# Sigmoid attention on TensorE: scores over all 128 partitions with a half-zero q, values grouped by image half

## The chip, the cores and the metric

The kernel runs on one core of one Trainium2 chip. Its engines are TensorE (PE in the profile, its weight loads PEld), VectorE (DVE), ScalarE (ACT), GpSimd (POOL) and SyncE (SP); each works through its own queue, and they wait for one another by semaphores. The metric is the device time in microseconds of one whole execution, median of 3 runs.

## The reference

The input is x, f32 of shape (32, 64, 16, 16). The reference is a chain of layers with small weights: convolutions and feed-forward blocks with a windowed attention between them, a channel attention over groups with a whitening, a slice attention, an LSTM, a sigmoid attention, and a router with 16 experts, the later ones with layer norms (`_ln_t`) between them. The stage of this change is the sigmoid attention; `t` is tokens, (32 images, 256 positions, 64 channels), all f32:

```python
    def _L3_attn_ref(input, q_weight):
        query = jnp.einsum('bnd,de->bne', input, q_weight)
        att = jax.nn.sigmoid(jnp.einsum('bnd,bmd->bnm', query, input))
        value = jnp.einsum('bnm,bmd->bnd', att, input)
        return value
...
    t = t + _L2_attn_ref(_ln_t(t), L2_attn_W_x, ...)
    t = t + _L2_ffn_ref(_ln_t(t), L2_ffn_U_i, ...)
    t = t + _L3_attn_ref(_ln_t(t), L3_attn_q_weight)
    t = t + _L3_ffn_ref(_ln_t(t), L3_ffn_gate_w, ...)
```

Keys and values are both the input itself, and the scores go through a sigmoid with no sum over a row.

## The kernel before

x lies as 128 partitions by 4096 columns: partitions 0 to 63 hold the 64 channels of the first 16 images, partitions 64 to 127 those of the other 16, and each image has 256 columns. A tile is 512 columns (TW), so it holds four images, two in each half of the partitions (h = 0, 1), two in its columns (b = 0, 1); there are 8 tiles. One launch goes through the stages one after the other, each behind a barrier of all engines. Here it is the sigmoid attention stage, `sigmoid_attention_stage` (L1687 to L1857), whose tiles in the profile begin with `sg_`.

Each engine has its part of the stage written out in program order, and `run` strings the steps together: step t finishes tile t (attend) and begins tile t+1 (prepare). On TensorE a step is: `scores(0)` (L1749), the q matmul of the next tile (L1773), `scores(1)`, four transposes of the next tile of x (L1779), `values(0)` and `values(1)` (L1759). Scores of image (h, b) go to a PSUM bank of their own, in two matmuls of 128 keys each (q = 0, 1) with 64 channels to contract; `scores(b)` waits once and issues four matmuls, h = 0 and h = 1 in turn, on partitions 0 to 63 and 64 to 127. `values(b)` also waits once and issues four, h in turn: 128 keys to contract, 64 output channels, which go to partitions 0 to 63 or 64 to 127 of the output bank.

ScalarE applies the sigmoid to each of the four banks (L1802), copies q out of PSUM between the second and the third (L1810), and makes one f16 piece of the experts' weights a step (L1815). VectorE copies the transposed x (L1847), adds the result to the residual (L1851) and makes the weights' second f16 piece (L1854). GpSimd copies the next normed tile into place (L1732). At the start of the stage VectorE and TensorE work out a scale for those weights (L1824 to L1839, L1737, L1739); this chain stands ahead of the first q matmul in TensorE's queue and ahead of VectorE's first copy.

Of the kernel before, what the change touches and what calls it, by code (L numbers as in the profile page):

```python
# [20 lines left out]
ACT = mybir.ActivationFunctionType  # L21
# [5 lines left out]
P = 128  # L27
C = 64
# [3 lines left out]
HW = SIDE * SIDE  # L32
COLS = HB * HW
TW = 512
# [53 lines left out]
def tile_of(ap, t):  # L88
    return ap[:, bass.ds(t * TW, TW)]
# [1603 lines left out]
def sigmoid_attention_stage(nc, m):  # L1693
# [3 lines left out]
    with ExitStack() as c:  # L1697
        def sb(name, shape, dt=F32):
            return c.enter_context(nc.sbuf_tensor(f"sg_{name}", shape, dt))

        sem = c.enter_context(StageSemaphores(nc, "sg"))
        x = sb("x", [P, 2, TW])
        qs = sb("qs", [P, 2, TW])
        xt = sb("xt", [P, 2, TW])
        att = sb("att", [P, 4, TW])
        top = sb("top", [P, 4])
        wscale, ones = sb("wscale", [P, 1]), sb("ones", [1, P])
        names = ("warm x_ready q_done q_ready xt_done xt_ready s_done att_ready v_done out_ready "
                 "scale_step turned spread scale_ready wh_ready wl_ready").split()
        s = {n: sem(n) for n in names}  # L1710
        block = c.enter_context(nc.Block())
        bank = m.bank
        SB = (6, 7, 3, 2)
# [20 lines left out]
        @block.tensor  # L1734
        def _(pe):
            pe.wait_ge(s["scale_step"], 2)
            pe.transpose(bank[2][0:1, 0:P], top[:, 0:1], p["ident"]).then_inc(s["turned"], 1)  # L1737
            pe.wait_ge(s["scale_step"], 4)
            pe.matmul(bank[3][:, 0:1], ones[:], top[0:1, 2:3], start=True, stop=True).then_inc(s["spread"], 1)  # L1739

            def step(t, k, prepare, attend):
                u = t + 1

                def scores(b):
                    pe.wait_ge(s["att_ready"], 4 * t + 2 * b + 2)
                    for q in range(2):
                        for h in range(2):
                            r = slice(C * h, C * (h + 1))
                            mm = pe.matmul(bank[SB[2 * b + h]][:, q * HW:(q + 1) * HW],  # L1749
                                           x[r, k, (2 * b + q) * P:(2 * b + q + 1) * P],  # L1750
                                           qs[r, k, b * HW:(b + 1) * HW], start=True, stop=True)
                            if q:
                                mm.then_inc(s["s_done"], 1)

                def values(b):
                    pe.wait_ge(s["att_ready"], 4 * t + 2 * b + 6)
                    for q in range(2):
                        for h in range(2):
                            mm = pe.matmul(bank[k][C * h:C * (h + 1), b * HW:(b + 1) * HW],  # L1759
                                           xt[:, k, (2 * b + q) * P + C * h:(2 * b + q) * P + C * (h + 1)],  # L1760
                                           att[:, 2 * b + h, q * HW:(q + 1) * HW], start=(q == 0), stop=(q == 1),
                                           skip_group_check=True)
                            if q:
                                mm.then_inc(s["v_done"], 1)

                if attend:
                    pe.wait_ge(s["q_ready"], t + 2)
                    pe.wait_ge(s["scale_ready"], 1)
                    scores(0)
                if prepare:  # L1770
                    pe.wait_ge(s["x_ready"], u + 1)
                    pe.wait_ge(s["q_ready"], u + 1)
                    pe.matmul(bank[4][:], p["q_w"], x[:, 1 - k, :], start=True, stop=True).then_inc(s["q_done"], 1)  # L1773
                if attend:
                    scores(1)
                if prepare:
                    pe.wait_ge(s["xt_ready"], u + 1)
                    for q in range(4):
                        mm = pe.transpose(bank[5][:, q * P:(q + 1) * P], x[:, 1 - k, q * P:(q + 1) * P], p["ident"])  # L1779
                    mm.then_inc(s["xt_done"], 1)  # L1780
                if attend:
                    pe.wait_ge(s["xt_ready"], t + 2)
                    pe.wait_ge(s["out_ready"], t + 1)
                    values(0)
                    values(1)

            run(pe, step)

        @block.scalar
        def _(act):  # L1790
            act.sem_inc(s["q_ready"], 1)
            act.sem_inc(s["att_ready"], 4)
            act.activation(att[:, 0, 0:1], p["ident"][:, 0:1], ACT.Sigmoid).then_inc(s["warm"], 1)
            act.wait_ge(s["warm"], 1)

            def step(t, k, prepare, attend):
                u = t + 1

                def weights(n):
                    act.wait_ge(s["s_done"], 4 * t + n + 1)  # L1800
                    act.wait_ge(s["v_done"], 4 * t + n + 1 + 4)
                    act.activation(att[:, n, :], bank[SB[n]][:], ACT.Sigmoid).then_inc(s["att_ready"], 1)  # L1802

                if attend:
                    weights(0)
                    weights(1)
                if prepare:
                    act.wait_ge(s["q_done"], u + 1)
                    act.wait_ge(s["v_done"], 4 * u + 4)
                    act.activation(qs[:, 1 - k, :], bank[4][:], ACT.Copy).then_inc(s["q_ready"], 1)  # L1810
                if attend:
                    weights(2)
                    weights(3)
                    w = bass.ds(t * TW, TW)
                    act.activation(m.wh[:, w], m.w12[:, w], ACT.Copy, scale=wscale[:, 0:1]).then_inc(s["wh_ready"], 1)  # L1815

            act.wait_ge(s["scale_ready"], 1)
            run(act, step)

        @block.vector  # L1820
        def _(dve):
            dve.sem_inc(s["xt_ready"], 1)
            dve.sem_inc(s["out_ready"], 2)
            dve.memset(ones[:], 1.0).then_inc(s["scale_step"], 1)  # L1824
            dve.tensor_reduce(top[:, 0:1], m.wtop[:], AXX, ALU.max).then_inc(s["scale_step"], 1)
            dve.wait_ge(s["turned"], 1)
            dve.tensor_reduce(top[0:1, 1:2], bank[2][0:1, 0:P], AXX, ALU.max).then_inc(s["scale_step"], 1)
            dve.wait_ge(s["scale_step"], 3)
            dve.tensor_scalar(top[0:1, 2:3], top[0:1, 1:2], 1e-30, None, ALU.max).then_inc(s["scale_step"], 1)
            dve.wait_ge(s["spread"], 1)  # L1830
            dve.tensor_copy(wscale[:], bank[3][:, 0:1]).then_inc(s["scale_step"], 1)
            dve.wait_ge(s["scale_step"], 5)
            bits = wscale[:].bitcast(mybir.dt.int32)
            dve.tensor_scalar(bits, bits, 0x7F800000, None, ALU.bitwise_and).then_inc(s["scale_step"], 1)
            dve.wait_ge(s["scale_step"], 6)
            dve.tensor_scalar(m.unscale[:], wscale[:], 2.0 ** -12 / XSCALE, None, ALU.mult)
            dve.reciprocal(top[:, 3:4], wscale[:]).then_inc(s["scale_step"], 1)
            dve.wait_ge(s["scale_step"], 7)
            dve.tensor_scalar(wscale[:], top[:, 3:4], 2.0 ** 12, None, ALU.mult).then_inc(s["scale_ready"], 1)  # L1839
            dve.wait_ge(s["scale_ready"], 1)  # L1840

            def step(t, k, prepare, attend):
                u = t + 1
                if prepare:
                    dve.wait_ge(s["xt_done"], u + 1)
                    dve.wait_ge(s["v_done"], 4 * u + 4)
                    dve.tensor_copy(xt[:, 1 - k, :], bank[5][:]).then_inc(s["xt_ready"], 1)  # L1847
                if attend:
                    dve.wait_ge(s["v_done"], 4 * t + 4 + 8)
                    xa = tile_of(m.xa, t)  # L1850
                    dve.tensor_tensor(xa, bank[k][:], xa, ALU.add).then_inc(s["out_ready"], 1)  # L1851
                    w = bass.ds(t * TW, TW)
                    dve.wait_ge(s["wh_ready"], t + 1)
                    dve.scalar_tensor_tensor(m.wl[:, w], m.w12[:, w], wscale[:, 0:1], m.wh[:, w], ALU.mult,  # L1854
                                             ALU.subtract).then_inc(s["wl_ready"], 1)

            run(dve, step)  # L1857
# [520 lines left out]
```

## Time and profile before

| | |
|---|---|
| median of 3 runs | 1407.96 us (1407.78 to 1409.02) |
| the profiled execution | 1407.78 us, span 1406.0 us |
| TensorE matmul busy | 1060.5 us, 75% |
| VectorE busy | 908.4 us, 65% |
| ScalarE busy | 518.2 us, 37% |
| GpSimd busy | 244.2 us, 17% |
| mean granted TensorE clock | 0.771 of full speed |

The span is the time from the first to the last instruction of the profiled execution. Busy shares are means over all stages, of which the sigmoid attention takes some 50 us. A row of the trace for TensorE names its array form as rows*columns: 64*128 uses 64 of the 128 rows, 128*64 uses 64 of the 128 columns. An f32 matmul is written down as two records, a transpose as one; a record's duration includes its way through the array, so records that follow one another overlap, and what one costs is the distance from start to start.

### The profile page before, as it was taken

What the parts mean: (1) busy time and instruction counts of PE and PEld (TensorE: products, weight loads), DVE (VectorE), ACT (ScalarE), POOL (GpSimd) and SP (SyncE); (2) the same over time, 40 slices, a digit from 0 to 9 for tenths busy, and PEclk for the clock granted to TensorE, in tenths of its full rate; (3) what the DMA queues carried; (4) which work ended last, traced back from release to release, by engine and by line L of the source; (5) the groups of instructions that cost most, each with busy time, mean ns of one, the idle gap of its engine ahead of it and who ended that gap; (6) DMA issues with size and microseconds to landing.
All of it is one profiled execution on the core that took longest, in us unless ns stands there. A gap on an engine that the chain in (4) does not pass through costs nothing. (4 is left out here: it accounts for less than half of the span.)

```text
span 1406.0 us, 27451 instructions
## 1 busy us (share of the span) xinstructions
PE 1060.5 (75%) x9518; PEld 602.7 (43%) x9518; DVE 908.4 (65%) x2751; ACT 518.2 (37%) x1338; POOL 244.2 (17%) x359
## 2 busy tenths in 40 slices
PE   6778776867899756566666666666884799999996
PEld 2366643353455534444444444443444333333332
DVE  6676835845677565555555555555346588888885
ACT  3533432453334322222222222223450544445552
POOL 3104012000000000000000000000100155555555
PEclk9889987967899965555555555556995899999998
DMA  8000000000000000000000000000000675554550
GB/s 282 0 2 1 1 2 1 0 1 1 1 0 0 1 1 0 0 0 0 0 0 0 0 0 0 0 0 1 0 0 1 108 160 123 127 127 120 122 123 28
DMA packets 23058, 46.97 MB, mean 33 GB/s; under 512 B 1616, under 2 KB 5840, under 8 KB 22608
## 3 DMA queue, kind: packets, MB, share of 16 engines
q1 hardware_dynamic: 22992, 46.10, 13.8%
q8 instruction: 41, 0.67, 0.2%
q14 instruction: 25, 0.20, 0.1%
HBM read 43.47 MB, written 2.62 MB: 33 GB/s over the span
## 5 line engine op out<-in xcount | busy, mean ns | idle before, releaser
L1588 PE MATMUL wide<-ls_h,ls_v 128*128 128x16 f16 x2304 | 104.6, 177 | 171.9 <-DVE ls_h L1682 171.9
L2095 ACT ACTIVATE ex_gated<-wide,unscale 128x1024 f32<-128x1024 f32 x128 | 142.1, 1113 | 138.8 <-PE wide L2061 138.7
L1588 PEld LDWEIGHTS wide<-ls_h,ls_v 128*128 128x128 bf16 x2304 | 81.5, 105 | 240.9 <-DVE ls_h L1682 240.9
L2111 DVE TENSOR_TENSOR ex_hid<-wide,ex_gated 128x1024 f32<-128x1024 f32 x128 | 155.9, 1223 | 44.3 <-ACT ex_gated L2095 39.1
L2037 POOL TENSOR_TENSOR ex_acc<-ex_part,ex_acc 128x512 f32<-128x512 f32 x120 | 152.4, 1270 | 94.9 <-DVE ex_part L2127 80.4
L1608 ACT ACTIVATE ls_gates<-wide 128x32 f32<-128x32 f32 x256 | 50.4, 197 | 228.6 <-PE wide L1593 228.6
L1669 DVE SCALAR_TENSOR_TENSOR ls_ig<-ls_gates 128x16 f32<-128x16 f32 x256 | 53.1, 208 | 121.3 <-ACT ls_gates L1608 121.3
L2073 PE MATMUL wide<-ex_hid,w 128*64 128x512 f32 x512 | 116.7, 598 | 0.0
L2061 PE MATMUL wide<-xh,wh 64*128 64x512 f16 x512 | 98.8, 382 | 4.7 <-PEq L81 3.2
L2061 PE MATMUL wide<-xh,wl 64*128 64x512 f16 x512 | 98.1, 379 | 0.0
L2061 PE MATMUL wide<-xl,wh 64*128 64x512 f16 x512 | 98.0, 379 | 0.0
L1614 ACT ACTIVATE ls_tc<-ls_cell 128x16 f32<-128x16 f32 x256 | 55.1, 215 | 104.9 <-DVE ls_cell L1673 104.9
L2127 DVE SCALAR_TENSOR_TENSOR ex_part<-wide,unscale,ex_d 128x1024 f32<-128x1024 f32 x64 | 81.8, 1282 | 15.4 <-PE wide L2073 10.6
L1626 POOL TENSOR_TENSOR ls_hx<-ls_hs,ls_unscale 128x128 f32<-128x128 f32 x32 | 14.6, 455 | 424.4 <-DVE ls_hs L1683 424.4
L1593 PE MATMUL wide<-ls_h,ls_v 128*128 128x16 f16 x1536 | 83.7, 177 | 0.0
L1682 DVE TENSOR_TENSOR ls_h<-ls_og,ls_tc 128x16 f16<-128x16 f32 x256 | 45.0, 176 | 50.3 <-ACT ls_tc L1614 50.3
L2073 PEld LDWEIGHTS wide<-ex_hid,w 128*64 128x64 f32 x512 | 33.8, 136 | 68.8 <-issue 65.5
L186 PE MATMUL wide<-xpad,L_diag 128*128 (+1 forms) x96 | 47.7, 650 | 17.5 <-DVE L_diag L309 10.0
L1593 PEld LDWEIGHTS wide<-ls_h,ls_v 128*128 128x128 bf16 x1536 | 60.4, 106 | 0.0
L272 DVE SCALAR_TENSOR_TENSOR L_acc<-xpad,L_taps,L_acc 128x528 f32<-128x528 f32 x80 | 56.9, 784 | 4.8 <-ACT L_acc L226 4.7
L2061 PEld LDWEIGHTS wide<-xh,wh 64*128 64x128 f16 x512 | 25.2, 94 | 73.7 <-issue 28.5
L1686 DVE SCALAR_TENSOR_TENSOR ls_hc<-ls_hs,ls_cell 128x16 f32<-128x16 f32 x256 | 51.8, 202 | 0.0
(362 smaller groups left out, 1999.9 us busy)
## 6 DMA issues: line engine op xcount, KB each, us to landing
ex_d<-route SPq DMA_DIRECT2D x64, 512.0 KB, 7.9
par_attn<-in_attn SPq DMA_DIRECT2D x1, 2704.0 KB, 13.5
par_rest<-in_rest SPq DMA_DIRECT2D x1, 2139.0 KB, 17.9
L_xin<-in_x SPq DMA_DIRECT2D x8, 256.0 KB, 5.9
w<-in_w SPq DMA_DIRECT2D x1, 2048.0 KB, 22.4
out<-ex_acc SPq DMA_DIRECT2D x16, 128.0 KB, 4.6
w<-in_w SPq DMA_DIRECT2D x1, 512.0 KB, 23.2
route<-ro_dt SPq DMA_DIRECT2D x8, 64.0 KB, 1.7
```

The source lines that it names most:

```text
L272: dve.scalar_tensor_tensor(acc_rows(k), rows_of(t, q), taps[:, q:q + 1], acc_rows(k), ALU.mult, ALU.add).then_inc(tap_step, 1)
L1588: pe.matmul(ig[:, g, :] if g < 2 else o, vp[part][:, g, :], h1[:], start=False, stop=False, skip_group_check=True)
L1593: mm = pe.matmul(ig[:, g, :] if g < 2 else o, vp[part][:, g, :], h2[:], start=False, stop=(part == 1), skip_group_check=True)
L1614: act.activation(tc[:], cell[:], ACT.Tanh).then_inc(s["tc_ready"], 1)
L1669: dve.scalar_tensor_tensor(ig[:], gates[:, 0, :], 1.0, gates[:, 1, :], ALU.add, ALU.mult)\
L1686: dve.scalar_tensor_tensor(hc[:], h32, 1.0 / SC, cell[:], ALU.mult, ALU.mult)\
L2037: pool.tensor_tensor(acc[:, t % 2, :], part[:, (e // 2) % 2, e % 2, :], acc[:, t % 2, :] if e else tile_of(m.xa, t), ALU.add)\
L2061: mm = pe.matmul(pair_of_up(G, j)[:, h * TW:(h + 1) * TW], weight[r, (2 * e + w) * HID:(2 * e + w + 1) * HID], x[r, t % 2, :], start=(n == ...
L2073: mm = pe.matmul(pair_of_down(G, r)[C * h:C * (h + 1), n % 2 * TW:(n % 2 + 1) * TW], m.w3[:, n % E * C:(n % E + 1) * C], hid[:, n % (2 * G ...
L2095: act.activation(gated[:, n % 2, :], pair_of_up(n // GS, 2 * (n % GS))[:], ACT.Silu, scale=m.unscale[:, 0:1]).then_inc(s["gated_ready"], 1)
L2111: dve.tensor_tensor(hid[:, n % (2 * GS), :], pair_of_up(n // GS, 2 * (n % GS) + 1)[:], gated[:, n % 2, :], ALU.mult).then_inc(s["hid_ready ...
L2127: dve.scalar_tensor_tensor(part[:, r], pair_of_down(G, r)[:].rearrange("p (e n) -> p e n", e=2), m.unscale[:, 0:1], d[:, G % GT, 2 * r:2 * ...
```

## The change

The q buffer `qs` (512 columns for each of two tiles) becomes `qz` with a second axis for h: `qz[:, k, h]` holds q of half h on that half's 64 partitions and zeros on the others. VectorE clears it once at the start, and ScalarE waits for that. ScalarE's copy of q becomes two copies of 64 partitions each, and the count of `q_ready` doubles. A score matmul now has all 128 partitions of x as its stationary operand and `qz[:, k, h]` as the moving one, so the zeros cancel the other half's channels. `scores` and `values` now take one image n = 2h + b at a time, with a wait for each, so the order of matmuls is by h first and then by b, instead of h in turn.

```diff
--- before.py
+++ after.py
@@ -1700,12 +1700,12 @@
 
         sem = c.enter_context(StageSemaphores(nc, "sg"))
         x = sb("x", [P, 2, TW])
-        qs = sb("qs", [P, 2, TW])
+        qz = sb("qz", [P, 2, 2, TW])
         xt = sb("xt", [P, 2, TW])
         att = sb("att", [P, 4, TW])
         top = sb("top", [P, 4])
         wscale, ones = sb("wscale", [P, 1]), sb("ones", [1, P])
-        names = ("warm x_ready q_done q_ready xt_done xt_ready s_done att_ready v_done out_ready "
+        names = ("zeroed warm x_ready q_done q_ready xt_done xt_ready s_done att_ready v_done out_ready "
                  "scale_step turned spread scale_ready wh_ready wl_ready").split()
         s = {n: sem(n) for n in names}
         block = c.enter_context(nc.Block())
@@ -1741,38 +1741,36 @@
             def step(t, k, prepare, attend):
                 u = t + 1
 
-                def scores(b):
-                    pe.wait_ge(s["att_ready"], 4 * t + 2 * b + 2)
+                def scores(n):
+                    h, b = n // 2, n % 2
+                    pe.wait_ge(s["att_ready"], 4 * t + n + 1)
                     for q in range(2):
-                        for h in range(2):
-                            r = slice(C * h, C * (h + 1))
-                            mm = pe.matmul(bank[SB[2 * b + h]][:, q * HW:(q + 1) * HW],
-                                           x[r, k, (2 * b + q) * P:(2 * b + q + 1) * P],
-                                           qs[r, k, b * HW:(b + 1) * HW], start=True, stop=True)
-                            if q:
-                                mm.then_inc(s["s_done"], 1)
-
-                def values(b):
-                    pe.wait_ge(s["att_ready"], 4 * t + 2 * b + 6)
+                        mm = pe.matmul(bank[SB[n]][:, q * HW:(q + 1) * HW],
+                                       x[:, k, (2 * b + q) * P:(2 * b + q + 1) * P],
+                                       qz[:, k, h, b * HW:(b + 1) * HW], start=True, stop=True)
+                    mm.then_inc(s["s_done"], 1)
+
+                def values(n):
+                    h, b = n // 2, n % 2
+                    pe.wait_ge(s["att_ready"], 4 * t + n + 5)
                     for q in range(2):
-                        for h in range(2):
-                            mm = pe.matmul(bank[k][C * h:C * (h + 1), b * HW:(b + 1) * HW],
-                                           xt[:, k, (2 * b + q) * P + C * h:(2 * b + q) * P + C * (h + 1)],
-                                           att[:, 2 * b + h, q * HW:(q + 1) * HW], start=(q == 0), stop=(q == 1),
-                                           skip_group_check=True)
-                            if q:
-                                mm.then_inc(s["v_done"], 1)
+                        mm = pe.matmul(bank[k][C * h:C * (h + 1), b * HW:(b + 1) * HW],
+                                       xt[:, k, (2 * b + q) * P + C * h:(2 * b + q) * P + C * (h + 1)],
+                                       att[:, n, q * HW:(q + 1) * HW], start=(q == 0), stop=(q == 1))
+                    mm.then_inc(s["v_done"], 1)
 
                 if attend:
-                    pe.wait_ge(s["q_ready"], t + 2)
+                    pe.wait_ge(s["q_ready"], 2 * t + 3)
                     pe.wait_ge(s["scale_ready"], 1)
                     scores(0)
+                    scores(1)
                 if prepare:
                     pe.wait_ge(s["x_ready"], u + 1)
-                    pe.wait_ge(s["q_ready"], u + 1)
+                    pe.wait_ge(s["q_ready"], 2 * u + 1)
                     pe.matmul(bank[4][:], p["q_w"], x[:, 1 - k, :], start=True, stop=True).then_inc(s["q_done"], 1)
                 if attend:
-                    scores(1)
+                    scores(2)
+                    scores(3)
                 if prepare:
                     pe.wait_ge(s["xt_ready"], u + 1)
                     for q in range(4):
@@ -1781,8 +1779,8 @@
                 if attend:
                     pe.wait_ge(s["xt_ready"], t + 2)
                     pe.wait_ge(s["out_ready"], t + 1)
-                    values(0)
-                    values(1)
+                    for n in range(4):
+                        values(n)
 
             run(pe, step)
 
@@ -1792,6 +1790,7 @@
             act.sem_inc(s["att_ready"], 4)
             act.activation(att[:, 0, 0:1], p["ident"][:, 0:1], ACT.Sigmoid).then_inc(s["warm"], 1)
             act.wait_ge(s["warm"], 1)
+            act.wait_ge(s["zeroed"], 1)
 
             def step(t, k, prepare, attend):
                 u = t + 1
@@ -1807,7 +1806,9 @@
                 if prepare:
                     act.wait_ge(s["q_done"], u + 1)
                     act.wait_ge(s["v_done"], 4 * u + 4)
-                    act.activation(qs[:, 1 - k, :], bank[4][:], ACT.Copy).then_inc(s["q_ready"], 1)
+                    for h in range(2):
+                        r = slice(C * h, C * (h + 1))
+                        act.activation(qz[r, 1 - k, h, :], bank[4][r, :], ACT.Copy).then_inc(s["q_ready"], 1)
                 if attend:
                     weights(2)
                     weights(3)
@@ -1821,6 +1822,7 @@
         def _(dve):
             dve.sem_inc(s["xt_ready"], 1)
             dve.sem_inc(s["out_ready"], 2)
+            dve.memset(qz[:], 0.0).then_inc(s["zeroed"], 1)
             dve.memset(ones[:], 1.0).then_inc(s["scale_step"], 1)
             dve.tensor_reduce(top[:, 0:1], m.wtop[:], AXX, ALU.max).then_inc(s["scale_step"], 1)
             dve.wait_ge(s["turned"], 1)
```

On TensorE, one step of the loop before. L1749 are scores, L1773 the q matmul, L1779 transposes, L1759 values; wide0 to wide3 are pairs of PSUM banks, and REGISTER_ALU and ISA rows belong to waits:

```order
L1745 ISA
L1749 MATMUL wide3<-sg_qs,sg_x 128x256 x4
L1773 MATMUL wide2<-sg_x,par_rest 128x512
L1745 REGISTER_ALU
L1749 MATMUL wide1<-sg_qs,sg_x 128x256 x4
L1779 MATMUL wide2<-par_conv0,sg_x 128x128 x4
L1783 REGISTER_ALU
L1756 REGISTER_ALU
L1759 MATMUL wide0<-sg_att,sg_xt 64x256 x4
L1756 REGISTER_ALU
L1759 MATMUL wide0<-sg_att,sg_xt 64x256 x4
```

The same step after the change, up to the second image's values; L1748 are scores, L1770 the q matmul, L1777 transposes, L1757 values:

```order
L1748 MATMUL wide3<-sg_qz,sg_x 128x256 x2
L1768 REGISTER_ALU
L1769 ISA
L1770 MATMUL wide2<-sg_x,par_rest 128x512
L1746 REGISTER_ALU
L1748 MATMUL wide1<-sg_qz,sg_x 128x256 x2
L1746 REGISTER_ALU
L1748 MATMUL wide1<-sg_qz,sg_x 128x256 x2
L1777 MATMUL wide2<-par_conv0,sg_x 128x128 x4
L1755 REGISTER_ALU
L1757 MATMUL wide0<-sg_att,sg_xt 64x256 x2
L1755 REGISTER_ALU
```

The kinds of work keep their places. Each call of four matmuls in which the halves alternated has become two calls of two matmuls of one half, with a wait between them.

On VectorE, the start of the stage before (`sg_top` and `sg_wscale` are the steps of the weights' scale):

```order
L1820 UNCONDITIONAL_BRANCH
L1824 MEMSET sg_ones 1x128
L1825 TENSOR_REDUCE sg_top<-wtop 128x1
L1827 TENSOR_REDUCE sg_top<-wide1 1x1
L1829 TENSOR_SCALAR sg_top<-sg_top 1x1
```

And after:

```order
L1821 UNCONDITIONAL_BRANCH
L1825 MEMSET sg_qz 128x2048
L1826 MEMSET sg_ones 1x128
L1827 TENSOR_REDUCE sg_top<-wtop 128x1
L1829 TENSOR_REDUCE sg_top<-wide1 1x1
```

The clear of `qz` stands ahead of the whole chain.

## Rows read from the trace of the kernel before

**Rows 1.** The page's table of engines: busy us, share of the span, instructions.

```profile
PE 1060.5 (75%) x9518; PEld 602.7 (43%) x9518; DVE 908.4 (65%) x2751; ACT 518.2 (37%) x1338; POOL 244.2 (17%) x359
```

**Rows 2.** Busy time by stretches of the stage, with TensorE's granted clock (PEclk).

```profile
core 0: us, PE busy (x) PEld busy (x) DVE busy (x) ACT busy (x) POOL busy (x), PEclk, DMA share, GB/s
...
987.50:990.80 3.30, 0.90 (x4) 0.59 (x4) 1.22 (x6) 1.49 (x2) 1.16 (x2) 0.50 0.00 0
990.80:994.29 3.49, 3.43 (x9) 1.88 (x10) 1.17 (x6) 0.60 (x1) 0.00 (x0) 0.50 0.00 0
994.29:999.66 5.37, 5.37 (x39) 2.85 (x35) 0.91 (x2) 3.37 (x6) 0.00 (x0) 1.00 0.00 0
999.66:1035.90 36.24, 35.89 (x246) 20.37 (x244) 13.61 (x20) 21.36 (x39) 3.68 (x6) 1.00 0.00 0
```

**Rows 3.** Timeline of one step: start us, us, engine, line, operation, form, count.

```profile
1014.73 1.95 PE L1759 MATMUL wide<-sg_att,sg_xt 128*64 128x256 f32 x16
...
1016.61 1.13 PE L1749 MATMUL wide<-sg_qs,sg_x 64*128 64x256 f32 x8
...
1016.88 0.61 POOL L1732 COPY sg_x<-xpad 128x512 f32 x1 [5.04 <-PE wide L1759]
...
1017.67 1.12 PE L1773 MATMUL wide<-sg_x,par_rest 128*128 128x512 f32 x2
...
1018.73 1.13 PE L1749 MATMUL wide<-sg_qs,sg_x 64*128 64x256 f32 x8
...
1019.79 0.66 PE L1779 MATMUL wide<-par_conv,sg_x 128*128 128x128 f32 x4
...
1020.38 0.44 PE L1759 MATMUL wide<-sg_att,sg_xt 128*64 128x256 f32 x2
```

**Rows 4.** Line 1749 in one call of scores: ns min/median/max, first and last start.

```profile
L1749 PE MATMUL wide<-sg_qs,sg_x x8: 376/376/480, 1016.6 to 1017.4; 64*128 64x256 f32 x8
```

**Rows 5.** Timeline of TensorE in the slice attention stage.

```profile
384.36 1.89 PE L1320 MATMUL wide<-sl_ex,sl_bm 128*128 128x256 f32 x8
386.09 0.60 PE L1281 MATMUL wide<-par_conv,sl_xps 128*128 128x128 f32 x4
386.52 1.02 PE L1294 MATMUL wide<-sl_xps,par_rest 128*128 128x512 f32 x2
387.38 0.60 PE L1309 MATMUL wide<-par_conv,sl_ex 128*128 128x128 f32 x4
```

**Rows 6.** Line 1320 in the same stretch: its weight loads.

```profile
L1320 PEld LDWEIGHTS wide<-sl_ex,sl_bm x8: 190/190/191, 383.9 to 385.7; 128*128 128x128 f32 x8
```

**Rows 7.** Timeline of TensorE around a matmul of 16 array columns.

```profile
396.36 1.88 PE L1288 MATMUL wide<-sl_xps,par_rest 128*16 128x512 f32 x4 [0.34 <-ACT sl_inv L1395]
398.16 1.13 PE L1294 MATMUL wide<-sl_xps,par_rest 128*128 128x512 f32 x2
```

**Rows 8.** Timeline of the last step; brackets hold idle time before and its releaser.

```profile
1033.55 2.00 PE L1749 MATMUL wide<-sg_qs,sg_x 64*128 64x256 f32 x16
...
1035.94 1.97 PE L1759 MATMUL wide<-sg_att,sg_xt 128*64 128x256 f32 x16 [0.40 <-ACT sg_att L1802]
...
1037.99 0.69 DVE L1851 TENSOR_TENSOR xa<-wide,xa 128x512 f32<-128x512 f32 x1 [2.94 <-PE wide L1759]
```

**Rows 9.** Single lines elsewhere, for prices: ns min/median/max.

```profile
L1910 ACT ACTIVATE ro_dt<-wide x8: 586/586/587, 1094.6 to 1099.6; 32x512 f32<-32x512 f32 x8
...
L1405 DVE MEMSET sl_temp<- x1: 485/485/485, 352.1 to 352.1; 128x512 f32 x1
...
L398 POOL MEMSET att_xw<- x1: 1804/1804/1804, 61.9 to 61.9; 128x2048 f32 x1
```

**Rows 10.** Timeline of the start of the stage.

```profile
989.11 0.17 DVE L1824 MEMSET sg_ones<- 1x128 f32 x1 [1.00 <-PEq L81]
...
990.79 2.07 PE L1773 MATMUL wide<-sg_x,par_rest 128*128 128x512 f32 x2
...
993.04 0.60 ACT L1810 ACTIVATE sg_qs<-wide 128x512 f32<-128x512 f32 x1 [2.57 <-PE wide L1773]
...
993.77 0.72 PE L1749 MATMUL wide<-sg_qs,sg_x 64*128 64x256 f32 x2
```

## What the change will do

> **What bounds the kernel now.** I read the table of engines first: TensorE is busy 75% of the span [rows 1], an average over stages that have little in common. The diff touches only the sigmoid attention stage, so I cut that stage into stretches by time [rows 2]. It runs from about 989 to 1040 us of 1406.0. In its steady part, 999.66 to 1035.90, TensorE works 35.89 of 36.24 us at the full clock (1.00), ScalarE 21.36, VectorE 13.61, GpSimd 3.68. Here TensorE alone sets the pace, and nothing else is near it.
>
> The timeline of one step, a tile of 512 columns, shows its order on TensorE [rows 3]: values, a call of scores, the q matmul of the next tile, a second call of scores, four transposes, values again. A step lasts 1020.38 - 1014.73 = 5.65 us. The trace writes two records for each f32 matmul and one for a transpose, so 16 score and 16 value records stand for 8 and 8 matmuls.
>
> The point to see is how long a record keeps the array. The eight score records of one call last 376 ns or more each [rows 4], yet all eight are over in 1017.67 - 1016.61 = 1.06 us. The slice attention stage has records of the same 256 columns and the same f32 type on the whole array, 128 rows by 128 columns: eight take 386.09 - 384.36 = 1.73 us [rows 5], 0.216 each. 1.06 us cannot hold eight of those. Score records use 64 of the 128 rows (form 64*128), h=0 and h=1 in turn, and value records 64 of the 128 columns (128*64), again in turn; so two run side by side in each slot of 0.216 us. Values agree: 16 records in 1.88 us, where single file would need 3.46.
>
> **What a step is made of.** By slots: 4+4 for scores and 8 for values, 16 x 0.216 = 3.46. The q matmul costs 0.86 where it follows work of its own form (387.38 - 386.52), four transposes 0.43 (386.52 - 386.09) [rows 5]. Together 4.75. The other 5.65 - 4.75 = 0.90 us goes to five changes of array form (values to scores, to q, to scores, to transposes, to values), 0.18 each. It shows at single places: q takes 1.06 between scores [rows 3] and its like 0.86 in rows 5.
>
> **What the change does to a step.** Scores: the stationary operand becomes x over all 128 partitions, and q stands in a buffer whose other half is zero. That is the same number of matmuls, 8, but each takes all rows, so none can have a neighbour: 16 records x 0.216 = 3.46 instead of 1.73. Values: the matmuls are the same, but both of n=0 and both of n=1 now use columns 0 to 63 and then n=2 and n=3 columns 64 to 127, with a wait ahead of each n. Neighbours in the queue want the same columns, so I count single file too: 3.46 instead of 1.73. Against that, scores, q and transposes all get the form 128*128, so three of the five form changes go: 3 x 0.18 = 0.54 back. Net 1.73 + 1.73 - 0.54 = +2.92 us, a step of 8.57. Does a matmul of few columns in single file take just its slot? The nearest row is a form 128*16 with 512 moving columns: four records from 396.36 to 398.16 [rows 7], 1.80 us, that is 4 x 0.43 and part of a form change, so yes.
>
> There are 8 tiles. In the last one TensorE waits 0.40 us for ScalarE between scores and values; from its first score record to VectorE's add it is 1037.99 - 1033.55 = 4.44 [rows 8]. Afterwards 32 slots (6.91), two form changes (0.36) and 0.2 until the last record is out give 7.47, +3.0, as any other step. So 8 x 2.92 = +23.4 us.
>
> The ScalarE copy of q becomes two copies of 64 partitions by 512. A ScalarE operation on 32 partitions by 512 takes 586 ns [rows 9], the copy of 128 partitions 0.60 us [rows 10], so half the partitions save nothing and one copy is added per tile. In the loop TensorE covers it: ScalarE has 21.36 us of work in 36.24 [rows 2], or 3.3 a step, and would have 3.9 of 8.57. It is uncovered once, at the start, where the first scores follow the q copy (993.04, 0.60 long, scores at 993.77 [rows 10]): +0.6 us; without cover it would be 0.6 in every step, 4.8.
>
> VectorE's clear of 128x2048 stands ahead of the chain that TensorE waits for at the start (reduce, transpose, reduce, spread, then the first q matmul). A clear of 512 took 485 ns [rows 9], the one of 128 takes 0.17 us [rows 10]: 0.82 ns an element, so 0.17 + 1920 x 0.82 = 1.75. Bounds: 0.49 (the 512 row itself) and 1.94 (four of it); GpSimd's clear of this very size took 1804 ns [rows 9]. The stage begins behind a barrier and nothing hides it: +1.8 us. The added wait in ScalarE's queue (for the clear) and the doubled q count are met long before, except for the copy just counted. GpSimd's copy of the next tile ends 1016.88 + 0.61 = 1017.49, 0.9 us into a step [rows 3]; q comes 1.9 us into one afterwards, so that wait only relaxes. Buffers grow, no transfer moves: this stretch has no DMA [rows 2].
>
> The clock is 0.50 (1.2 GHz) from 987.50 on, while TensorE works 0.90 of 3.30 us, and stays there to 994.29, while it works 3.43 of 3.49; then it is 1.00 [rows 2]. The rise comes 3.5 us after the first q matmul, at 990.79 [rows 10]. If it keeps that distance nothing is lost; if it comes later, the first eight full-array score records at half clock cost 1.73 us more. I take +0.5 and keep 0 to 1.7.
>
> **Sum.** 23.4 + 0.6 + 1.8 + 0.5 = +26.3 us. The profiled execution took 1407.78 us around its span of 1406.0, and is 0.2 below the median of 1407.96. 1407.8 + 26.3 = 1434.1; I say 1434.
>
> **A rule against the trace.** In rows 5 a record starts every 0.216 us though each loads its own weights, for 190 ns by the records of the loads [rows 6]; they load behind the stream. The Trainium skill, "TensorE: Matmul & The Clock Gate", Part 3 (packing small matmuls), says that a weight load overlaps with matmuls in flight only where its row group differs, which matmuls over all rows cannot offer. By that rule each new record would bare its load, the first rival below; the trace disagrees in rows 5.
>
> The five changes of form cost 0.18 us each as counted from rows 3 and 5. The Trainium skill, "TensorEngine Tiling", Key Properties, says that a change of tiling mode drains the engine; by that rule the change could only gain, and it does gain its 0.54 a step.
>
> **Rivals.**
> *Bare weight loads.* The new matmuls could behave as the q matmul does behind scores, whose two records take 0.2 us more than in rows 5: 0.1 for each of 16 score records, 0.05 for each of 16 value records with half the weight columns. That is +2.4 a step, less 0.15 already counted: 8 x 2.25 = +18, so 1452. For it: q in rows 3. Against it: the eight records of rows 5 and the four of rows 7. 5%.
> *Values stay packed.* If only the end of n=1 ran beside the start of n=2, a slot a step goes, -1.7 us, which my range takes in. If TensorE paired all of them across the waits, only scores would lose: 26.3 - 8 x 1.73 = 12.5, so 1420. For it: nothing in the rows but that values are packed today. Against it: the first four matmuls all want one column half. 6%.
> *Faster.* If pairing gained nothing, and records that overlap were only written down so, a record alone would cost 0.108; scores and values would stay at 3.46 together and the saved form changes would be left: 8 x -0.54 + 2.4 at the start = -1.9, so 1406. It decides once a full record takes under (3.46 + 0.54 - 0.3) / 32 = 0.116 us. Rows 5 show 0.216 at this width. 2%.
>
> **How the numbers follow.** My forecast has 87%. Its own range is 1431 to 1437: the clear (0.5 to 1.9), the clock (0 to 1.7), the one slot (-1.7), and a microsecond or so either way for later rises of the clock, shifted by 26 us. For the tails I open it to 1430 to 1439. Under 0.2%, 2.8 us, this kernel's time can't be told from no change. Faster 2% (the last rival), within 0.2% 1%, slower 97%.
>
> **What would show it.** Right: score records of form 128*128, 16 in 3.46 us; value records in single file, no two starting together; q 0.86 and transposes 0.43 long between scores; a step near 8.57; TensorE still without gaps; a 128x2048 clear of about 1.8 us and the first q near 992.6; ScalarE at 3.9 of 8.57. Wrong: pairs among the value records (a step near 6.8), score records 0.3 apart (a step near 10.8), TensorE waiting in the loop for q copies, or a stage that keeps its length.

## The result: slower, by five microseconds less than forecast

| | before | changed |
|---|---|---|
| median of 4 runs | 1408.39 us (1407.78 to 1409.02) | 1431.39 us (1426.37 to 1431.62) |
| ratio | | 1.0152, 95% interval 1.0131 to 1.0174 |
| the profiled execution | 1407.78 us, span 1406.0 | 1435.47 us, span 1433.7 |
| one step of the stage | 5.65 us | 7.74 us |
| stage, ScalarE's table load to the next stage's | 51.15 us | 72.66 us |
| first q matmul behind the table load | 1.81 us | 3.95 us |

The ratio is +21.4 us (18.4 to 24.5). The forecast was +26.3, with 1430 to 1439 as its range; 1.0152 times the median of 1407.96 shown with the profile is 1429.4, just below that range. (The median of the changed kernel alone, 1431.39, lies in it; the ratio is used because executions of either kernel scatter by several us, as the experiments show.) The sign and the stage were right, and the size was too large by some 5 us in 26.

The page of the changed kernel, its table of engines, against [rows 1]:

```profile
PE 1084.8 (76%) x9518; PEld 628.6 (44%) x9518; DVE 912.1 (64%) x2752; ACT 524.7 (37%) x1346; POOL 244.5 (17%) x359
```

TensorE has the same 9518 records and is busy 24 us longer; VectorE has one instruction more (the clear), ScalarE eight (the second q copies), nothing else.

The timeline of TensorE over one step of the changed kernel, against [rows 3]; columns are start us, us, engine, line, operation, form, count:

```profile
1031.19 2.86 PE L1757 MATMUL wide<-sg_att,sg_xt 128*64 128x256 f32 x16
1033.98 1.99 PE L1748 MATMUL wide<-sg_qz,sg_x 128*128 128x256 f32 x8
1035.81 1.02 PE L1770 MATMUL wide<-sg_x,par_rest 128*128 128x512 f32 x2
1036.67 1.89 PE L1748 MATMUL wide<-sg_qz,sg_x 128*128 128x256 f32 x8
1038.40 0.60 PE L1777 MATMUL wide<-par_conv,sg_x 128*128 128x128 f32 x4
1038.93 0.43 PE L1757 MATMUL wide<-sg_att,sg_xt 128*64 128x256 f32 x1
```

Scores are in single file over all rows: eight records in 1036.67 to 1038.40, 1.73 us, 0.216 each. The q matmul takes 0.86 instead of 1.06 and the transposes 0.53 instead of 0.59, as form changes have gone. But the values take 1033.98 - 1031.19 = 2.79 us, where single file is 3.46 plus a change of form and the old order took 1.88. How that is, the weight loads of those values show (the same stretch in three parts; columns are us, busy us and number of weight loads in it, clock, DMA share, GB/s):

```profile
1031.19:1032.10 0.91, 0.60 (x5) 1.00 0.00 0
1032.10:1033.00 0.90, 0.72 (x8) 1.00 0.00 0
1033.02:1033.98 0.96, 0.41 (x3) 1.00 0.00 0
```

Nearly equal parts of 0.9 us hold 5, 8 and 3 loads. Single file would need four parts of this length. Read in program order, the four records of n=0 run alone (the fifth load is already n=1's first), then the four of n=1 run beside the four of n=2, and n=3's four run alone: 12 slots, not 16. So n=2's first matmul starts, at 1032.11, while three records of n=1 that stand ahead of it in the queue have still to start, the next at 1032.32.

Two views of the start of the stage follow. The timeline, against [rows 10], with idle time and releaser in brackets:

```profile
993.23 1.28 ACT L1791 ACT_TABLE_LOAD   x1 [5.85 <-PEq L81]
...
993.78 1.76 DVE L1825 MEMSET sg_qz<- 128x2048 f32 x1 [1.41 <-PEq L81]
...
997.18 2.07 PE L1770 MATMUL wide<-sg_x,par_rest 128*128 128x512 f32 x2
...
999.46 1.21 ACT L1811 ACTIVATE sg_qz<-wide 64x512 f32<-64x512 f32 x2 [4.73 <-PE wide L1770]
...
1000.80 3.77 PE L1748 MATMUL wide<-sg_qz,sg_x 128*128 128x256 f32 x8 [0.69 <-ACT sg_qz L1811]
```

The clear took 1.76 us against 1.75 forecast, and stands 0.55 us behind the table load where the small clear stood 0.13 behind it before, so it delays the first q by 2.14. The two q copies take 1.21 for 0.60. Busy time by stretches, against [rows 2] (columns as there):

```profile
991.70:997.18 5.48, 0.88 (x3) 0.58 (x3) 3.01 (x7) 1.49 (x2) 1.16 (x2) 0.50 0.00 0
997.18:1005.40 8.22, 7.53 (x17) 4.72 (x17) 1.38 (x6) 2.38 (x4) 0.00 (x0) 0.50 0.00 0
...
1010.77:1057.19 46.42, 46.42 (x229) 33.41 (x228) 12.26 (x18) 24.42 (x42) 3.68 (x6) 1.00 0.00 0
```

In this execution the clock rose 8.2 us after the first q, not 3.5, so that the first step was partly done at 1.2 GHz. In the loop TensorE is busy 46.42 of 46.42 us at the full clock: it is still the only bound. The last step, against [rows 8], takes 1063.74 - 1057.19 = 6.55 us from its first score record to VectorE's add, instead of 4.44:

```profile
1057.19 3.72 PE L1748 MATMUL wide<-sg_qz,sg_x 128*128 128x256 f32 x16
1060.84 2.86 PE L1757 MATMUL wide<-sg_att,sg_xt 128*64 128x256 f32 x16
...
1063.74 0.69 DVE L1853 TENSOR_TENSOR xa<-wide,xa 128x512 f32<-128x512 f32 x1 [5.09 <-PE wide L1757]
```

### The profile page after: what moved, and what is told of

It is laid out like the page before. It is cut to its first block and busy times, and to the rows that moved or that the text cites. A ratio compares the mean times of both kernels' runs of the same rounds, so it can differ in the third digit from the quotient of the medians.

```text
span 1433.7 us, 27490 instructions
## 1 busy us (share of the span) xinstructions
PE 1084.8 (76%) x9518; PEld 628.6 (44%) x9518; DVE 912.1 (64%) x2752; ACT 524.7 (37%) x1346; POOL 244.5 (17%) x359
```

## The experiments

Executions of one kernel differ more than the first four showed: in the later runs the kernel before ranged from 1402.75 to 1417.86. Ratios below are each against the kernel before on the same chip, with their 95% interval; for kernels with a single execution only the steps and the stage are given. At the full clock a step repeats to 0.01 us in each trace, the last one aside, so the step is the measure of the mechanism.

| kernel | step us | stage us | first q / first scores behind table load | ratio |
|---|---|---|---|---|
| before, twice | 5.65 | 51.15, 52.23 | 1.81 / 4.80 | |
| changed, twice | 7.74 | 72.66, 70.43 | 3.95 / 7.58 | 1.0156 (1.0106 to 1.0207) |
| changed, values in turn | 6.82 | 64.88 | 3.96 / 7.58 | 1.0095 (1.0064 to 1.0127) |
| changed, values 0, 2, 1, 3 | 6.87 | 65.28 | 3.95 / 7.57 | |
| changed, one wait for values | 8.14 | 76.34 | 3.96 / 7.58 | |
| before, values by column half | 6.56 | 59.12 | 1.81 / 4.80 | 1.0047 (1.0028 to 1.0065) |
| values in turn, scores on half rows | 7.36 | 73.09 | 3.95 / 7.57 | |
| the same, q behind all scores | 6.26 | 63.78 | 3.95 / 7.57 | |
| changed, clear behind the chain | 7.74 | 69.14 | 1.81 / 6.29 | 1.0151 (1.0096 to 1.0206) |
| before, clear added | 5.65 | 53.91 | 3.95 / 6.94 | 1.0027 (0.9997 to 1.0057) |
| before, q behind all scores | 5.30 | 49.88 | 1.80 / 4.80 | 0.9968 (0.9939 to 0.9997) |
| the same, first q early | 5.30 | 49.66 | 0.89 / 4.56 | 0.9989 (0.9962 to 1.0017) |

### Values back in turn

```diff
-                    for n in range(4):
-                        values(n)
+                    values(0)
+                    values(1)
```

with `values(b)` as before the change (h in turn inside q, one wait for each b), and ScalarE's wait for the earlier values made one count for all four images.

> The changed kernel with the values matmuls back in their old order, both halves of the columns in turn, one wait for each pair of images. Theory A (a matmul runs beside the one before it only where the two want different halves of the array; the changed order leaves 12 slots of 0.216 us for the 16 value records): values take 8 slots again, 1.88 us instead of 2.79, the step 7.74 - 0.86 = 6.87 us, the whole 8 x 0.86 = 6.9 us less than the changed kernel, about 1424.5. Theory B (value records cost what they cost because of the four waits, not their order): two waits fewer give at most 0.2 us a step, 1430. Scores must stay at 16 records in 3.46 us under both.

Step 6.82, 0.91 less than the changed kernel; ratio 1.0095 against the changed kernel's 1.0152 and 1.0156. TensorE's timeline in this kernel:

```profile
1013.74 1.95 PE L1758 MATMUL wide<-sg_att,sg_xt 128*64 128x256 f32 x16
1015.62 1.99 PE L1748 MATMUL wide<-sg_qz,sg_x 128*128 128x256 f32 x8
1017.45 1.02 PE L1773 MATMUL wide<-sg_x,par_rest 128*128 128x512 f32 x2
```

Sixteen value records in 1.88 us, while scores keep 1.83 for eight. Theory A holds, theory B is out. So of the changed kernel's +2.09 a step, 0.91 is the order of the values and 1.17 what scores cost with their form changes.

### Values by column half in the kernel before

```diff
-                    values(0)
-                    values(1)
+                    for n in range(4):
+                        values(n)
```

Here, too, `values(n)` takes one image with a wait of its own (for that image's sigmoid, which in this kernel come in another order), and ScalarE waits for all four earlier values.

> The kernel before with nothing changed but the order of the values matmuls (both images of columns 0 to 63, then both of columns 64 to 127, each with its wait). Scores on half the rows as before, no clear, one q copy. Theory A: 12 slots instead of 8, step 5.65 + 0.86 = 6.51 us, whole 1408.4 + 8 x 0.86 = 1415.3, and the clock at the stage's start rises where it did before. Theory B (the pulled-forward half depends on scores being over all rows, and here the values go single file as first predicted): step 7.38, whole 1422.

Step 6.56, +0.91, with scores untouched, and +0.5% on the whole. The same 0.91 from both sides: the values' order costs this whatever form the scores have, and 12 slots are not an effect of full-row scores. 0.91 is a little more than four slots of 0.216 (0.86).

### Values in the order 0, 2, 1, 3

```diff
-                    for n in range(4):
+                    for n in (0, 2, 1, 3):
```

The counts of the waits follow the new order, and ScalarE waits for all four earlier values.

> The changed kernel with the four calls of values in the order n = 0, 2, 1, 3, so that the halves change every two matmuls (four records) instead of every four matmuls (eight records). Theory A with a look-ahead of about four records: each call of four records runs beside the next, 8 slots, values 1.9 us, step 6.87, whole near 1424.5. Theory C (TensorE can start only the very next matmul beside the running one): runs of two still leave single files, the pairs being only at the borders, so 12 or more slots, values 2.7 us or longer, step 7.6 or more.

Step 6.87, 0.05 more than fully in turn; theory C falls. The timeline:

```profile
1015.24 2.00 PE L1757 MATMUL wide<-sg_att,sg_xt 128*64 128x256 f32 x16
1017.17 1.99 PE L1748 MATMUL wide<-sg_qz,sg_x 128*128 128x256 f32 x8
```

1.93 us for 16 records though four in a row want the same half. With runs of four records (two f32 matmuls) of one half, 0.05 us is all that is lost; runs of eight leave four alone at each end.

### One wait ahead of all values

```diff
-                    pe.wait_ge(s["att_ready"], 4 * t + n + 5)
+                    if n == 0:
+                        pe.wait_ge(s["att_ready"], 4 * t + 8)
```

> The changed kernel with one wait for all four sigmoid results ahead of the values instead of four waits; the order of the matmuls stays 0, 1, 2, 3. Theory A (a limit of the look-ahead, some four records): values keep their 12 slots and 2.79 us, plus up to 0.4 us of waiting ahead of them. Theory D (the waits between the calls hold the second half's matmuls back): without them the second half starts with the first, 8 slots, 1.9 us, step about 7.0.

```profile
1017.36 2.86 PE L1758 MATMUL wide<-sg_att,sg_xt 128*64 128x256 f32 x16 [0.34 <-ACT sg_att L1802]
1020.15 1.13 PE L1748 MATMUL wide<-sg_qz,sg_x 128*128 128x256 f32 x4
```

Values take 1020.15 - 1017.36 = 2.79 us, as with four waits, and 0.34 of waiting stands ahead of them: step 8.14. The waits between the calls do not hold the second half back; theory D falls. Against a single wait, the four of the change were worth 0.4 us a step; the two waits of the values in turn do as well, as TensorE is busy in all 6.82 us of that step.

### Scores on half the rows in the changed order

```diff
-                                       x[:, k, (2 * b + q) * P:(2 * b + q + 1) * P],
-                                       qz[:, k, h, b * HW:(b + 1) * HW], start=True, stop=True)
+                                       x[C * h:C * (h + 1), k, (2 * b + q) * P:(2 * b + q + 1) * P],
+                                       qz[C * h:C * (h + 1), k, h, b * HW:(b + 1) * HW], start=True, stop=True)
```

on top of the values in turn.

> The kernel with values in turn, and its score matmuls cut back to 64 rows (form 64*128), but in the changed order: both images of rows 0 to 63, then the q matmul, then both of rows 64 to 127. Theory A (neighbours in the queue must want different parts of the array; with q between the halves there are none): single file, 16 slots though each matmul uses half the rows, and all five form changes are back: step 6.82 + 0.54 = 7.36 us. Theory B (the narrow form alone is what lets them pair): 8 slots, step 5.65.

```profile
1016.22 1.99 PE L1748 MATMUL wide<-sg_qz,sg_x 64*128 64x256 f32 x8
1018.14 1.13 PE L1773 MATMUL wide<-sg_x,par_rest 128*128 128x512 f32 x2
1019.20 1.99 PE L1748 MATMUL wide<-sg_qz,sg_x 64*128 64x256 f32 x8
```

Eight half-row records still take 1.92 us, where the same form took 1.06 in [rows 3]. Step 7.36, as theory A said. A narrow form earns nothing by itself here; what counts is that a neighbour wants the other half.

### The same with q behind all four score calls

The four score calls stand together ahead of q (and ScalarE's four sigmoids ahead of its q copy).

> As the kernel before it, but with q and the transposes behind all four score calls, so that the eight records of rows 0 to 63 stand directly ahead of the eight of rows 64 to 127. If the look-ahead of four records that the values showed holds for row halves too: 12 slots, scores 2.7 us, three form changes, step about 6.2 us. If row halves can't be looked ahead to across a wait: 16 slots, step about 7.0. If they pair fully: step 5.3.

```profile
1012.48 2.96 PE L1748 MATMUL wide<-sg_qz,sg_x 64*128 64x256 f32 x16
1015.37 1.13 PE L1773 MATMUL wide<-sg_x,par_rest 128*128 128x512 f32 x2
```

16 records in 2.89 us, 12 slots and the changes of form at both ends; step 6.26. The weight loads in three parts of this stretch:

```profile
1012.47:1013.44 0.97, 0.85 (x5) 1.00 0.00 0
1013.44:1014.40 0.96, 0.92 (x8) 1.00 0.00 0
1014.43:1015.30 0.87, 0.55 (x3) 1.00 0.00 0
```

5, 8 and 3, as with the values. The look-ahead of four records holds for halves of the rows as for halves of the columns. The scores of each image go to a PSUM bank of their own and all values of a tile to one bank, so the bank does not set it. Nor does a span of time: in the first step of this kernel the clock was still at half, a record cost twice as much, and the parts, twice as long, hold the same numbers of loads:

```profile
994.98:996.84 1.86, 1.50 (x5) 0.50 0.00 0
996.84:998.70 1.86, 1.69 (x8) 0.50 0.00 0
998.72:1000.56 1.84, 1.00 (x3) 0.50 0.00 0
```

All matmuls here are f32 with 256 moving columns, so whether four records or two matmuls are the measure, and what holds for other sizes, was not tried.

### The clear alone, and the clear moved

The clear added to the kernel before, of a buffer nothing reads:

```diff
+            dve.memset(blank[:], 0.0)
             dve.memset(ones[:], 1.0).then_inc(s["scale_step"], 1)
```

> The kernel before with one instruction added, a clear of 128x2048 on VectorE (of a buffer that nothing reads) at the head of its part of the stage. Theory A: the first q matmul starts 1.8 to 2.2 us later in the stage, steps stay 5.65, the stage is 53.1 to 55 us (the upper end where the clock rises later too), the whole +2 to +4 us. Theory B: hidden, within 0.5 us of before.

The first q starts 3.95 us behind the table load instead of 1.81, so +2.14 as in the changed kernel, and the stage is 53.91. The whole, 1.0027, can't be told from no change. In the changed kernel the clear was moved behind the chain instead:

```diff
-            dve.memset(qz[:], 0.0).then_inc(s["zeroed"], 1)
...
             dve.tensor_scalar(wscale[:], top[:, 3:4], 2.0 ** 12, None, ALU.mult).then_inc(s["scale_ready"], 1)
+            dve.memset(qz[:], 0.0).then_inc(s["zeroed"], 1)
```

> The changed kernel with the clear moved behind the scale chain on VectorE, so that it runs beside the q matmul and the transposes. Theory A (the clear delays the chain by its whole length because nothing covers it): the first q matmul starts 1.8 us after the table load's start as in the kernel before, instead of 3.95; ScalarE's q copy then waits about 0.5 us for the clear; net 1.3 to 1.8 us less than the changed kernel, plus up to 2 us if the clock rises earlier relative to the work. Theory B (the barrier or the table load sets the start, not the clear): no change.

```profile
989.88 2.08 PE L1770 MATMUL wide<-sg_x,par_rest 128*128 128x512 f32 x2
...
991.16 1.76 DVE L1841 MEMSET sg_qz<- 128x2048 f32 x1 [0.38 <-issue]
...
993.01 1.21 ACT L1811 ACTIVATE sg_qz<-wide 64x512 f32<-64x512 f32 x2 [3.45 <-DVE sg_qz L1841]
```

The first q is back at 1.81, and then the q copy waits for the clear: it starts 3.13 us after the first q, where it is 2.25 in [rows 10], so it waits some 0.9 us and not the 0.5 expected. The first scores start 6.29 behind the table load, 1.3 less than 7.58, which is theory A's lower end. In this trace and in the second one of the changed kernel (below) the clock rises equally late, 3.5 us after the first q, and the stages, 69.14 and 70.43, differ by the same 1.3. In the time of the whole it can't be seen (1.0151 against 1.0156).

### Both kernels once more

> The changed kernel once more, unaltered, for more executions beside the kernel before. By the trace its stage is 72.7 us against 51.3, +21.4, of which about 2 us is work at half clock at the stage's start. Steps must again be 7.74 us whatever the time of the execution. Theory A (the step is fixed, what differs between executions of one kernel is when TensorE's clock rises and falls): difference to before +19 to +23 us, and this profile's first step again holds several us at half clock. Theory B (the profiled +27.7 us was typical): +27.

> The kernel before once more, unaltered, for a second profile of it. Theory A (only the clock differs between executions of one kernel): steps again 5.65 us and the first q matmul 1.8 us after the table load's start; the stage's length and that of other stages differ from the first profile by the clock alone, the stage by 0 to 3 us, the whole by up to 10. Theory B (the first profile is typical to within 1 us in every stage).

Steps are 7.74 and 5.65 again. In the second profile of the changed kernel the clock rose 3.5 us after the first q, at 994.45, so the several us of the first step at half clock that were expected did not come again:

```profile
990.96:994.45 3.49, 2.92 (x7) 1.39 (x6) 1.16 (x6) 1.19 (x2) 0.00 (x0) 0.50 0.00 0
994.45:1000.00 5.55, 5.42 (x24) 4.17 (x25) 0.47 (x2) 3.58 (x7) 0.00 (x0) 1.00 0.00 0
```

and its stage was 70.43 us, 2.2 shorter than in the first. In the second profile of the kernel before the rise came 5.8 us after the first q, not 3.5, and the stage was 52.23, 1.1 longer. So the first pair of profiles overstates the change and the second understates it (21.5 and 18.2 for the stage); first q, first scores and steps are alike in both, and what differs is when the clock rose. The two profiles in which it rose 3.5 us after the first q, the first before and the second changed, differ by 70.43 - 51.15 = 19.3 us in the stage. That is the change's price at equal clock.

Other stages scatter too, though no line of theirs was changed. ScalarE's table load at the start of this stage stands at 988.98 and 983.66 us before, at 993.23 and 987.00 changed, and what follows the stage is 365.9 and 367.0 us before, 367.8 and 366.1 changed: no difference that repeats beyond the spread of one kernel. Of the 27.7 us between the first two profiled executions, 21.5 lie in the stage.

### In the kernel before, q next to the transposes

```diff
                     scores(0)
+                    scores(1)
                 if prepare:
...
-                if attend:
-                    scores(1)
```

on TensorE, and on ScalarE four sigmoids ahead of the q copy. The rest is the kernel before.

> The kernel before with q moved behind both calls of scores, next to the transposes, which have its array form; ScalarE does its four sigmoids first and the q copy after them. Three form changes a step instead of five. Theory A (a form change costs 0.18 us of TensorE's time whatever else): step 5.65 - 0.36 = 5.29 us in seven steps, the whole -2.5 us, faster than both kernels. Theory B (later q copy or later sigmoids make TensorE wait): step 5.6 or more, no gain or a loss; the place to look is the first score record's wait for the q copy.

Busy time by stretches in one step, in the columns of [rows 2]: scores, q, transposes, values, and the whole step.

```profile
1012.18:1014.11 1.93, 1.93 (x19) 1.47 (x17) 1.35 (x2) 0.69 (x2) 0.62 (x1) 1.00 0.00 0
1014.11:1015.07 0.96, 0.96 (x5) 0.43 (x3) 0.00 (x0) 0.96 (x3) 0.00 (x0) 1.00 0.00 0
1015.07:1015.60 0.53, 0.53 (x6) 0.36 (x4) 0.00 (x0) 0.53 (x2) 0.00 (x0) 1.00 0.00 0
1015.60:1017.48 1.88, 1.88 (x18) 1.06 (x17) 0.69 (x1) 0.98 (x2) 0.00 (x0) 1.00 0.00 0
1012.18:1017.48 5.30, 5.30 (x41) 3.32 (x39) 2.04 (x3) 3.16 (x6) 0.62 (x1) 1.00 0.00 0
```

5.30 for 5.65, two form changes of 0.18 less, and TensorE without a gap. The ratio is 0.9968 (0.9939 to 0.9997), -4.5 us with some 2.5 expected and 7 x 0.35 = 2.5 explained by the steps; the interval holds both, and almost reaches no change. The clock rose 5.9 us after the first q here; against the second profile of the kernel before, with 5.8, the stage is 52.23 - 49.88 = 2.35 us shorter. So the gain is shown by the steps and the stage, and only just by the time of the whole.

The next kernel has the same steps and, in addition, the first q matmul ahead of the last step of the scale chain on TensorE.

> The kernel with q behind all scores, and in addition the very first q matmul ahead of the scale chain's last step on TensorE, while ScalarE waits for the scale only ahead of its first weight piece. Steps 5.30 as without it. Theory A (TensorE's idle time at the stage's start is on the path): first q 0.9 us earlier in the stage, first scores 0.5 to 1 us earlier and the clock's rise with them; the stage 0.5 to 2 us shorter than 50.0. Theory B (the chain to the scale ends last anyway): the first scores start where they did.

The first q starts 0.9 us earlier, but the first scores only 0.24 (4.56 against 4.80 behind the table load), since they wait for the scale chain, whose last matmul now stands behind that q. That is less than half of what theory A expected, and theory B is nearer. 0.9989 (0.9962 to 1.0017) can't be told from no change, nor from the version without it.

## Why the prediction missed in size

- *TensorE bounds the stage, and nothing else comes near.* Right: 46.42 of 46.42 us in the changed loop; ScalarE has 24.42 of it.
- *Half-array matmuls run in pairs, whole-array ones alone at 0.216 us.* Right. The rival of bare weight loads (0.3 apart, 1452) did not occur: the 128*128 scores start every 0.216.
- *Values in single file, 16 slots.* This step failed. It was argued from the order in the queue alone: both matmuls of n=0 and both of n=1 want one column half, so no neighbours. In fact TensorE starts work for the other half, past the wait, when the one ahead still has four records to go. That leaves 12 slots, so a step is 7.74 and not 8.57: 0.83 x 8 = 6.6 us too many. The last step shows it too: it took 6.55 us, where 7.47 was forecast. The forecast had named this mechanism for one slot (-1.7 us) and for all eight (1420); it was four. No row that it used bounded the number, and the sum should have carried 8 to 16 slots as bounds instead of treating 16 as settled: the rival of all eight got 6%, and nothing stood between it and one slot.
- *Three form changes saved, 0.54 a step.* Right: the scores' part, 6.82 - 5.65 = 1.17, is 1.73 - 0.56. The transposes took 0.53 and not the 0.43 named as a sign, since values of another form still follow them.
- *Clear +1.8.* The clear itself was right (1.76 us for 1.75), its delay 2.14: it started 0.4 later behind the table load than the small clear, in the changed kernel and in the one with the clear added alike. Moved behind the chain, it has 0.38 us of idle time ahead of it too, for which the profile shows no releaser ("issue"). So the 0.4 goes with this long clear and not with its place; why is open.
- *Second q copy +0.6 at the start, covered in the loop.* Right: from the first q to the first scores it is 3.63 instead of 2.99, and no wait for q copies appears in the loop.
- *Clock +0.5, within 0 to 1.7.* Mis-sized as a range. In two profiles the rise came 3.5 and 8.2 us after the first q in the changed kernel, and the stage differed by 2.2 us for it; the kernel before, with 3.5 and 5.8, differs by 1.1. As both kernels vary, its share of the difference can't be given to a microsecond.

By the steps: 8 x 2.09 + 2.14 + 0.64 = 19.5 us, where the pair of profiles with equal clock shows 19.3; both lie inside the measured 18.4 to 24.5. What remains of the 21.4 was not told apart from the scatter between executions. By the same parts the forecast was 6.8 us too high at equal clock (26.3 against 19.5): 6.6 for the slots and 0.5 for the clock, less 0.3 for the clear. That the measured time lies only 0.6 us below the range, and the median alone inside it, is luck: the measured +21.4 stands 1.9 above what the parts give.

The Trainium skill ("TensorE: Matmul & The Clock Gate", Part 3), in its list of what overlaps, lets a weight load overlap with matmuls in flight only for another row group. These traces disagree with that twice: loads of full-array matmuls hide behind the stream (0.216 a record), and loads for another column half run ahead too (8 loads in the middle 0.90 us, 5 and 3 around it). The same part also says that a load into the background weight buffer is pulled ahead, and that would fit the first; the prediction used the narrower sentence alone.

## What to carry to other kernels

In these kernels half-array matmuls share TensorE only with near neighbours that want the other half. So write the halves in turn, at most two f32 matmuls of one half in a row; with runs of four, half of what pairing gives is lost (12 slots, between 8 when all are paired and 16 in single file). Zero-padding an operand to the whole array throws the pairing away and here earned only form changes (0.54 us a step), and some of these can be had without it by putting work of one form side by side (0.35 us a step). When a step is a sum of slots, check each part's number of slots for bounds from both sides, as the one that is taken for certain decides the size.

## What was not expected of the hardware

- TensorE looks ahead by four records across a wait: in runs of eight records per half, 12 slots for 16 records, for column halves (2.79 us) and row halves (2.89 us) alike, independent of the waits between calls, and the same at half clock. Matmuls of the second half start ahead of records of the first that stand before them in the queue.
- A clock that stays low for long while TensorE is nearly always busy. With scores on half the rows in single file, the rise came 17.4 us after the first q, and the first step took 8.97 us instead of 7.36. The stretch up to it, in the columns of [rows 2]:

```profile
991.29:1008.70 17.41, 16.72 (x45) 9.32 (x44) 2.08 (x7) 5.36 (x9) 0.00 (x0) 0.50 0.00 0
```

TensorE was busy 16.72 of 17.41 us at half clock. It was seen in one execution, and in the one with q behind the scores the rise came 14.0 us after the first q; the cause was not tried.
